# Row scales of a quantised feed-forward part: fewer GpSimd steps, the last ones moved to VectorE

### What is the reference?

```python
def rmsnorm(x):
    return x * jax.lax.rsqrt(jnp.mean(x * x, axis=-1, keepdims=True) + EPS)      # EPS = 1e-05
def act_quant(x):
    scale = 127.0 / jnp.clip(jnp.max(jnp.abs(x), axis=-1, keepdims=True), 1e-05)
    q = jnp.clip(jnp.round(x * scale), -128.0, 127.0) / scale
    return x + jax.lax.stop_gradient(q - x)
def bitlinear(x, w, b):                      # weight_quant: the weights become -1, 0 or 1 times a scale
    return jnp.einsum('bsd,fd->bsf', act_quant(rmsnorm(x)), weight_quant(w)) + b
def ffn(x, w1, b1, w2, b2):
    return bitlinear(jax.nn.gelu(bitlinear(x, w1, b1), approximate=False), w2, b2)

x = x + jnp.tanh(g_xattn[0]) * spectral_attention(_layernorm(x), ctx_1024, ...)
x = x + jnp.tanh(g_ffn[0]) * ffn(_layernorm(x), w1, b1, w2, b2)                  # the part of the change
x = x + jnp.tanh(g_xattn[1]) * causal_attention(_layernorm(x), ctx_1024, ctx_1024)
x = x + jnp.tanh(g_ffn[1]) * mixture_of_experts(_layernorm(x), ...)
```

### What was edited?

The first scale's chain on GpSimd becomes three operations, since (var + eps)^-1/2 followed by the second norm is one power of var * (1 + eps) + eps^2. GpSimd now gives only RR (the row's inverse norm) and R1 = 127 * RR. Everything that needs the row maximum (CL, SC, INV, K) is now computed by VectorE at the head of its steps "int1" and "int2", with a reciprocal in place of the power -1. The order of the steps stays as it is.

```diff
-    counts.update(dve_f=9)
+    counts.update(pool_f=4, dve_f=17)
...
-            def quant_cols(mx, rr, k, sc, deq):
-
-                link_f(g.tensor_tensor(CL, mx, rr, ALU.mult))
-                link_f(g.tensor_scalar(CL, CL, 1e-5, None, ALU.max))
-                g.tensor_scalar(sc, CL, deq[:, 0:1], None, ALU.mult)
-                link_f(pw(INV, CL, 2))
-                link_f(g.tensor_tensor(INV, INV, rr, ALU.mult))
-                return g.tensor_scalar(k, INV, 127.0, None, ALU.mult)
...
                     pool.wait_ge(s_stats_f, 3 * it + 1)
-                    link_f(g.tensor_scalar(VE_F, mv_f[:, :, 1], EPS, None, ALU.add))
-                    link_f(pw(RSTD_F, VE_F, 0))
-                    link_f(g.tensor_tensor(MS, mv_f[:, :, 1], RSTD_F, ALU.mult))
-                    link_f(g.tensor_tensor(MS, MS, RSTD_F, ALU.mult))
-                    link_f(g.tensor_scalar(MS, MS, EPS, None, ALU.add))
-                    link_f(pw(R1, MS, 0))
-                    link_f(g.tensor_tensor(RR, R1, RSTD_F, ALU.mult))
-                    pool.wait_ge(s_stats_f, 3 * it + 2)
-                    quant_cols(MX, RR, K1, SC1, deq1).then_inc(s_cols_f, 1)
+                    link_f(g.tensor_scalar(VE_F, mv_f[:, :, 1], 1.0 + EPS, EPS * EPS, ALU.mult, ALU.add))
+                    link_f(pw(RR, VE_F, 0))
+                    g.tensor_scalar(R1, RR, 127.0, None, ALU.mult).then_inc(s_cols_f, 1)
                 elif name == "int2_cols":
                     pool.wait_ge(s_square, it * TILES + TILES)
                     link_f(g.tensor_scalar(MS, SS, 1.0 / F, EPS, ALU.mult, ALU.add))
-                    link_f(pw(R1, MS, 0))
-                    pool.wait_ge(s_stats_f, 3 * it + 3)
-                    quant_cols(MX2, R1, K2, SC2, deq2).then_inc(s_cols_f, 1)
+                    link_f(pw(RR, MS, 0))
+                    g.tensor_scalar(R1, RR, 127.0, None, ALU.mult).then_inc(s_cols_f, 1)
...
+            def quant_cols(mx, k, sc, deq):                     # on VectorE
+
+                link_f(v.tensor_tensor(CL, mx, RR, ALU.mult))
+                link_f(v.tensor_scalar(CL, CL, 1e-5, None, ALU.max))
+                v.tensor_scalar(sc, CL, deq[:, 0:1], None, ALU.mult)
+                link_f(v.reciprocal(INV, CL))
+                link_f(v.tensor_tensor(k, R1, INV, ALU.mult))
...
                 elif name == "int1":
                     dve.wait_ge(s_cols_f, 2 * it + 1)
+                    dve.wait_ge(s_stats_f, 3 * it + 2)
+                    quant_cols(MX, K1, SC1, deq1)
...
                 elif name == "int2":
                     dve.wait_ge(s_cols_f, 2 * it + 2)
+                    dve.wait_ge(s_stats_f, 3 * it + 3)
+                    quant_cols(MX2, K2, SC2, deq2)
```

### What did one profiled run look like?

One profiled execution on the slowest core, in us unless ns is written; L12 is line 12 of the kernel. 1 busy time (PEld: TensorE's weight loads), 2 busy tenths in 40 slices (PEclk: granted clock), 3 DMA queues, 4 the chain that ended last, 5 costly groups with the idle time before them and its releaser, 6 DMA issues.

```text
span 352.7 us, 5368 instructions; the slowest of 8 cores (347.4 to 352.7 us)
## 1 busy us (share of the span) xinstructions
PE 286.2 (81%) x1856; PEld 205.1 (58%) x1856; DVE 230.1 (65%) x569; ACT 171.5 (49%) x254; POOL 134.9 (38%) x400
## 2 busy tenths in 40 slices
PE   0952659486787888998988798869998999999995
PEld 0541334253345467875755685555877876788884
DVE  2249746768965989697486959992766685065212
ACT  2265175423746554545676536442386447534241
POOL 7705467311666770143833950532703103320000
PEclk9996586969899999999999999895999999999999
DMA  6999310000000000000000000000000000000000
GB/s 155 303 332 335 112 30 0 0 0 3 0 4 0 2 0 0 2 1 2 0 32 1 2 0 1 3 0 2 0 2 30 1 2 2 2 0 30 2 0 30
DMA packets 5963, 12.51 MB, mean 35 GB/s; under 512 B 1265, under 2 KB 4785, under 8 KB 5426
## 3 DMA queue, kind: packets, MB, share of 16 engines
q1 hardware_dynamic: 5938, 12.18, 11.1%
HBM read 11.13 MB, written 1.05 MB: 35 GB/s over the span
## 4 chain that ended last, share of the span: by engine, by line
PE 39%; DVE 29%; POOL 12%; ACT 7%; issue 6%; DMA 3%; SPq 1%; POOLq 0%; DVEq 0%; ACTq 0%
PE ps L902 11%; PE ps L911 11%; DVE q_pad L1442 5%; DVE prod_sb L569 4%; DMA probs<-in_w_t 3%; PE ps L804 3%; POOL st L1101 2%; PE ps L715 2%; PE ps L844 2%; PE ps L697 2%; PE ps L738 2%; PE ps L806 2%; DVE raw_kv L569 2%; DVE xacc L1519 2%; SPq L606 1%
## 5 line engine op out<-in xcount | busy, mean ns | idle before, releaser
L911 PE MATMUL ps<-moe_sb,relu_sb 128*128 128x256 f32 x288 | 68.4, 381 | 0.4 <-ACT relu_sb L1053 0.4
L902 PE MATMUL ps<-y_t,moe_sb 128*128 128x256 f32 x288 | 68.5, 382 | 0.0
L911 PEld LDWEIGHTS ps<-moe_sb,relu_sb 128*128 128x128 f32 x288 | 53.7, 190 | 8.3 <-ACT relu_sb L1053 0.8
L902 PEld LDWEIGHTS ps<-y_t,moe_sb 128*128 128x128 f32 x288 | 53.5, 190 | 7.5 <-issue 0.4
L1519 DVE SCALAR_TENSOR_TENSOR xacc<-ps,gate,xacc 128x256 f32<-128x256 f32 x64 | 27.9, 477 | 31.0 <-PE ps L911 30.7
L1051 ACT ACTIVATE relu_sb<-ps 128x512 f32<-128x512 f32 x36 | 21.4, 594 | 46.8 <-PE ps L902 46.8
L1193 POOL TENSOR_SCALAR_AFFINE_SELECT probs<-probs 128x256 f32<-128x256 f32 (+1 forms) x48 | 24.9, 538 | 34.4 <-ACT probs L943 33.5
L943 ACT ACTIVATE probs<-ps 128x512 f32<-128x512 f32 x48 | 25.3, 600 | 12.6 <-PE ps L697 12.5
L1442 DVE TENSOR_REDUCE q_pad<-ps 128x2 f16<-128x512 f32 (+1 forms) x48 | 29.9, 688 | 2.0 <-PE ps L697 1.6
L1053 ACT ACTIVATE relu_sb<-relu_sb 128x512 f32<-128x512 f32 x36 | 22.7, 630 | 1.2
L943 ACT ACTIVATE q_t<-ps 128x1024 f16<-128x1024 f16 x16 | 16.1, 1020 | 14.1 <-PE ps L738 14.1
(11 more groups left out here) (185 smaller groups left out, 549.3 us busy)
## 6 DMA issues: line engine op xcount, KB each, us to landing
moe_sb<-in_moe_t SPq DMA_DIRECT2D x2, 2304.0 KB, 18.7
probs<-in_w_t SPq DMA_DIRECT2D x2, 1024.0 KB, 10.4
x_all<-in_x SPq DMA_DIRECT2D x4, 256.0 KB, 11.2
ctx_all<-in_ctx_in SPq DMA_DIRECT2D x4, 256.0 KB, 6.4
out_x<-xacc SPq DMA_DIRECT2D x4, 256.0 KB, 2.2
wkv_sb<-in_wkv_t SPq DMA_DIRECT2D x1, 512.0 KB
b_sb<-in_b SPq DMA_DIRECT2D x1, 512.0 KB, 11.3
dft_sb<-in_dft SPq DMA_DIRECT2D x1, 256.0 KB, 5.0
```

The source lines that it names most:

```text
L902: last = mm(up_ps[:, m * S:(m + 1) * S], moe1_sb[:, c, at + m * 128:at + (m + 1) * 128], y_t[:, c, u % BUFS, :], start=c == 0, stop=c == 1)
L911: last = mm(down_ps[:, t * 256:(t + 1) * 256], relu_sb[:, g % HIDDEN_BUFFERS, m, t * 128:(t + 1) * 128], moe2_sb[:, m, at:at + 256], start ...
```

### How long did it take before?

| | value |
|---|---|
| median of 3 runs | 354.19 us (354.11 to 354.66) |
| profiled execution, its own time | 354.66 us |
| its span, slowest core | 352.7 us (cores 347.4 to 352.7) |
| TensorE matmul busy | 286.2 us (81%) |
| VectorE busy | 230.1 us (65%) |
| ScalarE busy | 171.5 us (49%) |
| GpSimd busy | 134.9 us (38%) |
| chain that ended last, by engine | PE 39%; DVE 29%; POOL 12%; ACT 7%; issue 6% |

### What did the forecast say?

Bound alternates: TensorE late; in the feed-forward part VectorE, and behind it TensorE, wait for GpSimd's small operations. Second scale 1.0 + batch 0 1.3 + batch 1 0.6 = 2.9 us, less 0.7, so 2.2: 352.0 us, range 349.4 to 354.6.

### Did it help?

Faster: a run takes 1.6% less time than it did.

The changed kernel takes 348.85 us (median of 4 runs, 347.76 to 349.80) against 354.39 us (354.11 to 354.66) for the kernel before, timed beside it. The ratio is 0.9843, with a 95% interval of 0.9805 to 0.9880. It is 5.5 us faster; 352.0 us had been predicted, with a range of 349.4 to 354.6 us.

The account below looks back on a forecast made before the run.

Parts of the forecast that it names:

- the mechanism of the prediction: Feed-forward part: VectorE waits for GpSimd's small operations; the change takes about 2.7 us off each K1 chain, 0.9 us off each K2.
- 0.7 us off: Deduction from the 2.9 us sum for what later steps absorb, leaving 2.2 us.
- the term of batch 1: First scale, int1: VectorE's 2.31 us wait less 1.0 us for the new set, 1.3 us earlier, counted as 0.6 us.
- that of batch 2: First scale, batch 2, like batch 3: lies under busy TensorE work, so nothing was counted.
- that of batch 0: First scale: int1 ends some 2.7 us earlier, but int1_T also waits for ScalarE's second weight conversion, leaving 1.3 us.
- the halving: Batch 1, int1 and attention heads: of 1.3 us only half, 0.6 us, counts, since TensorE has fillers and other stages.
- The second scale: Ahead of int2 in four batches: VectorE's 5.0 us of waits vanish, 4 x 1.0 us of work replaces them, 1.0 us net.
- The batch that loses: Second scale: in one batch the change loses, as GpSimd now works beside VectorE's other steps; no separate size given.
- one more stretch at 1.2 GHz: TensorE's clock: shifted gaps make 6 us of work there, normally 3 us, giving about 355.2 us; slower overall 0.11.

### Why was the prediction right in direction and too small?

**The main cause.** Each batch's quantised part multiplies its rows by a scale K1 in VectorE's step int1, and by a second scale K2 in its step int2. In the kernel before, VectorE stood idle at the head of int1 until GpSimd had worked through a chain of thirteen small operations: 9.7 us in three of four batches, plus 5.0 us ahead of int2 in four. In the kernel after these waits are 0.2 us. VectorE works its list in order, so it handed the earlier start on to the steps behind. The first scale is the larger part: with it alone changed the kernel stood 4.0 us ahead of the kernel before at 238 us, and with both 6.15 us; with the second alone it was 0.8 us ahead there, and its whole time fell by 0.3%. With the whole change and GpSimd loaded with dummy operations up to 137 us of work (135 us before), the kernel kept its gain within the noise (0.9879 against 0.9843 of the time before, intervals overlapping). So it is the earlier scales that count, and not GpSimd's lighter load; one step of 1.3 us, told below, does come from GpSimd's other work starting earlier.

So the mechanism of the prediction was right and its sum too small. It added up 2.9 us and took 0.7 us off, where 6.15 us had arrived by 238 us. Short were the term of batch 1 by 1.0 us, that of batch 2 by 0.6 us, that of batch 0 by some 0.5 us, and a term of 1.3 us behind batch 2 was not there.

**Batch 0, right but for the clock.** The prediction said that int1 would end 2.7 us earlier but that only 1.3 us would count, because ScalarE's weight conversion ends next. VectorE's pass came 2.8 us earlier, and the transposes behind it came 1.1 us earlier, waiting for that conversion, which itself started 0.1 us later. About 0.5 us came on top until the first GELU: on the slowest cores TensorE's granted clock was 0.50, its 1.2 GHz level, from 54 to 58 us, in the first product, in the kernel before and 1.00 in the kernel after; seven of eight cores had a stretch at 1.2 GHz there before, and two of eight after. The Trainium skill's page "TensorE: Matmul & The Clock Gate", section "What's actually happening", says that the throttled rate is the default and that activity releases it. That agrees with this stretch, where TensorE had been busy 0.63 us between 50 and 54 us in the kernel before, whose clock fell within them, and 1.45 us in the kernel after, whose clock did not.

**Batch 1, the step that failed.** The prediction took the wait of VectorE, 2.31 us, less 1.0 us of new operations, so 1.3 us, and counted only half, 0.6 us, because TensorE had fillers and other work there. The first pass of int1 did come about 1.5 us earlier relative to VectorE's pass ahead of it (3.0 us from start to start before, 107.44 to 110.44 us, and 1.5 us after, 105.43 to 106.96 us, medians of the cores), near the 1.3 us. But the halving was wrong. ScalarE's GELU of that batch waits for VectorE's pass that scales the first product (hid), which is behind int1 and the attention heads in VectorE's queue, and the GELU came 2.1 us earlier. Of this 0.5 us was given back at the batch's second GELU, since VectorE then waits for TensorE's product of keys and values. So TensorE's other work took a quarter and not half, and 1.6 us lasted where 0.6 us had been counted. The passes of int1 also became 0.74 us shorter (1.79 us beside GpSimd's 128x512 copy, 1.05 us without it), but that is not in the 1.6 us: when the copy was held back in the changed kernel, to run beside the passes again, they took 1.40 us, the first GELU was 0.2 us later, and the lasting step was 1.6 us as before.

The Trainium skill's page "SBUF — State Buffer", section "Who interferes with whom", says that a VectorE instruction in a 2-port mode and a GpSimd instruction contend for one shared port pair, and that the loser is blocked for the whole instruction. That they contend agrees with this case. The whole block does not show: against a copy of 1.50 us VectorE's passes lost 0.74 us once and 0.35 us once, and in the second case the copy lost 0.29 us as well.

**Batch 2, missed.** The prediction said "nothing", since TensorE was busy. The transposes of int1 had waited 0.38 us for VectorE in the kernel before, and the copy of them came 0.6 us earlier. A busy engine that still shows a wait for the changed step has something to give.

**The second scale, right in its own steps.** 1.0 us was predicted, as 5.0 us of waits less four times 1.0 us of new work. The new operations measured 0.93 us a set. With the second scale alone the steps at int2 were 0.6 us earlier, 0.4 us later and 0.5 us earlier in batches 1, 2 and 3, where VectorE had waited 1.45, 0.60 and 1.55 us for the old chain. The batch that loses does so because its wait was shorter than the new set, and not because GpSimd works beside VectorE, as the prediction had it. That the whole time of this kernel, 0.9969 of the time before (0.9953 to 0.9984), was 1.1 us less is close to the 1.0 us partly by luck, for it also holds the gain told next and two losses: 0.9 us between 154 and 166 us, and more at the low clock behind 238 us.

**Missed behind batch 2.** The prediction had no term for GpSimd's other work. In the query stage the kernel gained another 1.3 us: VectorE's query pass of batch 3 waited 2.70 us for GpSimd's logistic steps in the kernel before and 1.63 us in the kernel after (medians of the cores). On one core, before and after (timelines):

```profile
207.73 0.73 DVE L1331 TENSOR_SCALAR q_a<-x_all,mv_a,st 128x256 f32<-128x256 f32 x2 [2.70 <-POOL st L545]
```

```profile
203.38 0.73 DVE L1323 TENSOR_SCALAR q_a<-x_all,mv_a,st 128x256 f32<-128x256 f32 x2 [0.97 <-POOL st L545]
```

The second scale brings this: with it alone changed the step is 1.3 us and the wait 1.27 us, with the first alone there is no step and the wait is 2.68 us. GpSimd's old chain for K2, which waited 0.64 us for VectorE's row maximum in batch 2 (one core), stood ahead of the logistic steps. Without it they began 4.2 us earlier and ended 0.95 us earlier, counted from ScalarE's exponential that feeds them. With the dummy operations they still began 1.8 us and ended 0.9 us earlier, and the step stayed; so this part is GpSimd's work moved forward, and the dummies did not undo it.

**Absorption and clock.** The prediction took 0.7 us off for what later steps absorb. At 238 us the kernel stood 6.15 us ahead. Then it lost 1.1 us by 247 us and 0.5 us by 261 us. The first is TensorE's clock. The piece of ScalarE's list between those two points, from an exponential to a square in the experts, took 7.51 us on each of the 18 cores read, over all kernels, whose TensorE had no stretch at the 1.2 GHz level within it, and 8.3 to 12.3 us on every other. Between 217 and 247 us six of eight cores have 3 to 14 us at that level, in both kernels, but not the same cores at the same work. The second is the new work itself: in batch 3 int1 stands behind the attention heads in VectorE's queue, which had waited 0.2 us for K1, so the five operations are pure delay; with them the first scale alone lost 0.5 us there too, and the second alone nothing. The end came 5.3 us earlier in the median of the cores' traces, 5.5 us in the measured times. So about as much was lost as the 0.7 us allowed, but not by absorption.

**How much the clock decides.** The prediction feared one more stretch at 1.2 GHz, at a cost of 3 us. It didn't occur in the kernel after, but it did with half the change: with the first scale alone TensorE fell to 0.60 of its clock at 270 to 274 us, and of 4.0 us ahead at 238 us only 1.4 us reached the end in the traces, 0.6% of the time by measurement. So the 5.5 us are the earlier scales, 6.1 us at their peak, less what stretches of low clock took and the new work in batch 3; the share of the clock differs between kernels and could not be foreseen from the trace of the kernel before.

### What carries over to other kernels?

Where an engine waits at the head of a step, follow that engine's own queue behind the step before discounting the gain: here VectorE's queue handed on 1.6 us that lasted, though TensorE had other work. Follow also what stands behind the removed chain on its old engine: here GpSimd's logistic steps, worth 1.3 us. Shorten a chain of dependent tiny operations first by algebra; seven operations made two gave, by the traces up to batch 2, 3.8 of the 4.0 us that the first scale brought with the move to VectorE as well. Judge half changes by traces along the span as well as by their time, since a stretch of low clock near the end can hide most of a real gain.

### What did the runs show of the hardware?

- A VectorE pass (two of 128x256, f32) took 0.62 us alone, 0.97 us beside a GpSimd copy of 128x512 that began 0.11 us after it, and 1.06 us beside one that began 0.05 us after it; the pass behind it took 0.43 us in the first two cases and 0.73 us in the third, while the copy took 1.50, 1.79 and 1.50 us. The offset of 0.05 us with 1.06 and 0.73 us came again on all six cores read of the kernel that keeps every operation on GpSimd.
- GpSimd's own 128x2 steps can stretch while VectorE works. In the logistic chain of the kernel after, on one core, the same operation of 0.21 us took 1.72 us once (timeline):

```profile
194.06 1.72 POOL L539 TENSOR_SCALAR st<-st 128x2 f32<-128x2 f32 x1
...
199.72 0.22 POOL L539 TENSOR_SCALAR st<-st 128x2 f32<-128x2 f32 x1
```

- TensorE's clock fell to the 1.2 GHz level behind a gap in one kernel (2.60 us busy of 4, then 0.60) and stayed at 1.00 behind one just as long in another (2.62 us busy of 4).
- What the low clock costs can be read from one piece of the program: from an exponential at 238 us to a square in the experts at 247 us took 7.51 us on every core read that was at full clock throughout (18), and 10.7 us on every one with 6.8 us of it at the 1.2 GHz level (19).
